# Audio tower on one core: row buffers four deep, weight units regrouped, two biases as one-row matmuls

**Profile.** The page is one execution under the profiler, slowest core; times in us unless marked ns, Lnnn a source line. Parts: engine busy times, 40 slices in busy tenths (PEclk is TensorE's granted clock), DMA queues, the critical chain, the costliest instruction groups (busy, mean ns, idle before and its releaser), DMA issues.

```text
span 1022.3 us, 26646 instructions
## 1 busy us (share of the span) xinstructions
PE 931.6 (91%) x7954; PEld 906.2 (89%) x7954; DVE 858.4 (84%) x1821; ACT 627.9 (61%) x1467; POOL 284.4 (28%) x221
## 2 busy tenths in 40 slices
PE   6898841589999999999999999999999999999985
PEld 5677731489999999999999999999999999999974
DVE  3888877588888888888888888888888888888954
ACT  1443530477766677777776667777777666777631
POOL 3167778001223121112212222222222222112213
PEclk9999965699999999999999999999999999999998
DMA  8899992741000100000015785200000000100001
GB/s 335 321 334 358 342 348 79 272 164 33 11 11 10 13 10 13 10 10 10 10 31 175 218 251 165 57 12 10 10 10 10 10 10 10 13 13 10 6 3 11
DMA packets 57223, 95.36 MB, mean 93 GB/s; under 512 B 9256, under 2 KB 38920, under 8 KB 57064
## 3 DMA queue, kind: packets, MB, share of 16 engines
q1 hardware_dynamic: 42440, 86.56, 24.5%
q0 software_dynamic: 14752, 8.44, 6.0%
HBM read 267.40 MB, written 32.82 MB: 294 GB/s over the span
## 4 chain that ended last, share of the span: by engine, by line
PE 82%; POOL 6%; DVE 4%; issue 3%; DMA 2%; ACT 1%; SPq 1%; POOLq 0%; DVEq 0%
PE bank L1061 51%; PE bank L1073 26%; POOL routed L648 6%; PE bank L383 1%; DMA xr<-routed 1%; PE bank L1050 1%; POOL rstd L620 1%; DMA wg<-wgate 1%; PE bank L408 0%; ACT xn L528 0%; DVE wst L349 0%; PE bank L413 0%; DVE feat_mid L1449 0%; PE bank L478 0%; DVE feat_mid L1443 0%
## 5 line engine op out<-in xcount | busy, mean ns | idle before, releaser
L1061 PE MATMUL bank<-feat_in,wb 128*128 128x128 f32 x4752 | 543.9, 276 | 5.4 <-DVE feat_in L1403 4.2
L1061 PEld LDWEIGHTS bank<-feat_in,wb 128*128 128x128 f32 x4752 | 538.3, 193 | 5.9 <-DVE feat_in L1403 4.5
L1073 PE MATMUL bank<-wb,feat_mid 128*128 128x128 f32 x2376 | 278.4, 276 | 9.4 <-DVE feat_mid L1449 9.4
L1073 PEld LDWEIGHTS bank<-wb,feat_mid 128*128 128x128 f32 x2376 | 272.5, 193 | 10.0 <-DVE feat_mid L1449 10.0
L1246 POOL DMA_INDIRECT out<-ye,tag x66 | 140.3, 2126 | 474.0 <-ACT ye L1182 442.5
L1155 ACT ACTIVATE g<-bank 128x256 f32<-128x256 f32 x66 | 25.3, 383 | 233.3 <-PE bank L1061 233.3
L1443 DVE SCALAR_TENSOR_TENSOR feat_mid<-u_mid,p_mid 128x256 f32<-128x256 f32 x264 | 94.5, 420 | 2.3
L648 POOL DMA_INDIRECT routed<-rows,pos x64 | 82.8, 1294 | 25.2 <-issue 18.9
L1254 POOL DMA_DIRECT2D tag<-routed x66 | 37.0, 560 | 185.8 <-DMA out<-ye,tag 174.7
L1123 ACT ACTIVATE dist_mid<-u_mid 128x256 f32<-128x256 f32 x264 | 87.4, 404 | 0.5 <-DVE u_mid L1411 0.5
L1429 DVE TENSOR_TENSOR a_mid<-a_mid,m_mid 128x1024 f32<-128x1024 f32 x66 | 80.7, 1223 | 0.5 <-ACT a_mid L1173 0.5
(11 more groups left out here) (133 smaller groups left out, 940.6 us busy)
## 6 DMA issues: line engine op xcount, KB each, us to landing
wb<-w_scaled SPq DMA_DIRECT2D x390, 512.0 KB
wst<-wraw SPq DMA_DIRECT2D x48, 576.0 KB, 8.0
wb<-wbase SPq DMA_DIRECT2D x396, 64.0 KB
w_scaled<-wst SPq DMA_DIRECT2D x42, 512.0 KB, 7.6
xr<-routed SPq DMA_DIRECT2D x66, 64.0 KB, 1.8
xs<-x SPq DMA_DIRECT2D x8, 250.0 KB, 5.6
out<-h SPq DMA_DIRECT2D x8, 234.0 KB
tag<-routed POOLq DMA_DIRECT2D x66, 1.0 KB, 1.9
```

The costliest lines, as they stand in the source:

```text
L1061: mm = pe.matmul(hid_ps[p][k // 2][:, k % 2, :], wb[k][:, c, :], feat_in[p][:, c, :], start=(c == 0), stop=(c == KC - 1))
L1073: mm = pe.matmul(y_ps[p], feat_mid[p][:, c, f, :], wb[4 + f][:, c, :], start=(f == 0 and c == 0), stop=(f == 1 and c == KC - 1))
```

**Timings so far.**

- median of three runs: 1026.51 us (1024.75 to 1028.21)
- profiled execution, its own time: 1024.31 us
- its span: 1022.3 us
- busy PE / DVE / ACT / GpSimd: 931.6 / 858.4 / 627.9 / 284.4 us
- PE waits for rows `xr` (L1050): 28.8 us, 3 times, longest 25.3
- PE waits for `am` (L449): 5.9 us, 8 times
- window 114 to 128 us: PE / DVE busy, DMA share: 12.15 / 12.46 us of 14, 0.99
- window 300 to 400 us: PE / DVE busy, DMA share: 100.00 / 89.44 us of 100, 0.08

**Task.**

```python
h = _L0_tok_ref(x, L0_tok_kernel, L0_tok_bias)            # 32 x 117 x 128
# attention on layernorm(h)
k = x @ Wk + bk; v = x @ Wv + bv; q = x @ Wq + bq
mem = q_t @ state; state = 0.9 * state + 0.1 * outer(k_t, v_t)   # per token t
h = h + mems @ Wo + bo
# experts on xt = layernorm(h)
def kan_linear(x, base_w, spline_w, scaler, grid):
    base = jax.nn.silu(x) @ base_w.T
    sb = b_splines(x, grid)
    return base + jnp.einsum('nic,oic->no', sb, spline_w * scaler[..., None])
topw, sel = jax.lax.top_k(xt @ gate_w.T, 2)               # topw: softmax of the two
for i in range(8):                                        # h1, h2: 128 -> 256, last: 256 -> 128
    ey = kan_linear(kan_linear(xt, w1[i]) * kan_linear(xt, w2[i]), w3[i])
    out = out + gi[:, None] * ey
h = h + out
```

**Patch.** Rows: `xr` has four buffers instead of two, and SyncE issues the load of tile t+3 instead of t+2 at tile t; the loops of PE and SyncE are unrolled by four. Weight units: the steps now have 3, 3, 3, 4, 4, 4, 4, 4, 4, 3 of them, at other places in DVE's order; the units from 36 on are worked behind a semaphore that GpSimd increments after its last scatter, and SyncE handles them from tile 1 on. Biases: that of v and that of the output enter PSUM as matmuls of one row of ones with the bias repeated four times; `v` is copied by ACT, and `hb` falls away. GpSimd waits for two semaphores ahead of the scatters instead of six.

```diff
-WPS = 4
...
+XR = 4
+IN_STEPS = (3, 3, 3, 4, 4, 4, 4, 4, 4, 3)
...
-        hb = [sb(f"hb{p}", [S, GB, D]) for p in range(2)]
...
-        xr = [sb(f"xr{p}", [TS, D]) for p in range(2)]
+        xr = [sb(f"xr{p}", [TS, D]) for p in range(XR)]
...
         def sp_weights(sp, it):
 
-            for n in range(it * WPS, min(it * WPS + WPS, NWG)):
+            for n in range(sum(IN_STEPS[:it]), sum(IN_STEPS[:it + 1])):
...
         def dve_weight(dve, it, i):
 
-            if it * WPS + i < NWG:
-                dve_unit(dve, it * WPS + i)
+            dve_unit(dve, sum(IN_STEPS[:it]) + i)
...
+            pe.matmul(v_ps, const("ones", 1)[:, 0:S], bvo[0:1].unsqueeze(1).broadcast_to([1, GB, D]),
+                      start=True, stop=False, skip_group_check=True)
             for b in range(GB):
-                mm = pe.matmul(v_ps[:, b, :], xnT[p][:, b * S:(b + 1) * S], wvo[:], start=True, stop=True)
+                mm = pe.matmul(v_ps[:, b, :], xnT[p][:, b * S:(b + 1) * S], wvo[:], start=False, stop=True,
+                               skip_group_check=True)
             mm.then_inc(s["v_done"], 1)
...
+            pe.wait_ge(s["kT_ready"], g + 1)
+            pe.matmul(o_ps, const("ones", 1)[:, 0:S], const("b_o", 1).unsqueeze(1).broadcast_to([1, GB, D]),
+                      start=True, stop=False, skip_group_check=True)
             pe.wait_ge(s["am_ready"], g + 1)
             pe.wait_ge(s["v_ready"], g + 1)
             for b in range(GB):
-                mm = pe.matmul(o_ps[:, b, :], am[p][:, b, :], v[p][:, b, :], start=True, stop=True)
+                mm = pe.matmul(o_ps[:, b, :], am[p][:, b, :], v[p][:, b, :], start=False, stop=True,
+                               skip_group_check=True)
             mm.then_inc(s["o_done"], 1)
...
             if due(g - 1):
-                act.wait_ge(s["hb_ready"], g - 1)
+                act.wait_ge(s["h_ready"], g - 1)
...
+        def act_v(act, g):
+
+            if not 0 <= g < NG:
+                return
+            p = g % 2
+            act.wait_ge(s["v_done"], g + 1)
+            if due(g - 1):
+                act.wait_ge(s["o_done"], g - 1)
+            nc.scalar.activation(v[p][:], v_ps, ACT.Copy).then_inc(s["v_ready"], 1)
 
...
                 pool.wait_ge(s["pos_ready"], g + 1)
-                pool.wait_ge(s["gate1_ready"], g + 1)
-                pool.wait_ge(s["gate2_ready"], g + 1)
-                pool.wait_ge(s["x2_ready"], g + 1)
                 pool.wait_ge(s["x2_copied"], g + 1)
-                pool.wait_ge(s["ids_ready"], g + 1)
...
-        def dve_hb(dve, g):
-
-            if not 0 <= g < NG:
-                return
-            p = g % 2
-            dve.wait_ge(s["y_biased"], g + 1)
-            ob = const("b_o", S).unsqueeze(1).broadcast_to([S, GB, D])
-            nc.vector.scalar_tensor_tensor(hb[p][:], y[p][:], 0.0, ob, ALU.max, ALU.add
-                                           ).then_inc(s["hb_ready"], 1)
-
...
-        def dve_v(dve, g):
-
-            if not 0 <= g < NG:
-                return
-            p = g % 2
-            dve.wait_ge(s["v_done"], g + 1)
-            if due(g - 1):
-                dve.wait_ge(s["o_done"], g - 1)
-            if not due(g):
-                dve.wait_ge(s["bvo_ready"], 1)
-            nc.vector.tensor_tensor(v[p][:], v_ps, bvo[:].unsqueeze(1).broadcast_to([S, GB, D]),
-                                    ALU.add).then_inc(s["v_ready"], 1)
-
...
-            nc.vector.tensor_tensor(h2[p][:], o_ps, hb[p][:], ALU.add).then_inc(s["h2_ready"], 1)
+            nc.vector.tensor_tensor(h2[p][:], o_ps, h[p][:], ALU.add).then_inc(s["h2_ready"], 1)
...
-            def load_rows(t, p):
-                if due(t - 1):
-                    sp.wait_ge(s["xT_done"], t - 1)
+            def load_rows(t, q):
+                if due(t - XR + 1):
+                    sp.wait_ge(s["xT_done"], t - XR + 1)
                 r = sp.value_load(tile_row[0:1, bass.ds(t, 1)], min_val=0, max_val=NE * REG)
-                sp.dma_start(xr[p][:], routed[bass.ds(r, TS), 0:D]).then_inc(row_loaded[p], 16)
+                sp.dma_start(xr[q][:], routed[bass.ds(r, TS), 0:D]).then_inc(row_loaded[q], 16)
 
...
-            load_rows(0, 0)
-            load_rows(1, 1)
-            load_rows(2, 0)
-            for n in range(NWG, 44):
-                sp_unit(sp, n)
+            for t in range(XR):
+                load_rows(t, t)
...
-            for t in range(8):
-                if t > 0:
-                    load_rows(t + 2, t % 2)
-                    if t > 3:
-                        last_blocks(t - 3)
-                    sp_expert_stored(sp, t)
-                    first_blocks(t)
-                if t == 1:
-                    for n in range(44, NWB):
-                        sp_unit(sp, n)
-            with sp.Fori(4, NT // 2 - 1) as j:
-                for p in range(2):
-                    load_rows(j * 2 + p + 2, p)
-                    last_blocks(j * 2 + p - 3)
-                    first_blocks(j * 2 + p)
-            last_blocks(NT - 5)
-            first_blocks(NT - 2)
-            last_blocks(NT - 4)
-            first_blocks(NT - 1)
+            units = {1: range(36, 43), 2: range(43, 46), 3: range(46, 47), 4: range(47, 48)}
+            for t in range(1, 8):
+                load_rows(t + 3, (t + 3) % XR)
+                if t > 3:
+                    last_blocks(t - 3)
+                sp_expert_stored(sp, t)
+                first_blocks(t)
+                for n in units.get(t, ()):
+                    sp_unit(sp, n)
+            with sp.Fori(2, NT // 4 - 1) as j:
+                for q in range(4):
+                    load_rows(j * 4 + q + 3, (q + 3) % XR)
+                    last_blocks(j * 4 + q - 3)
+                    first_blocks(j * 4 + q)
+            for t in range(NT - 6, NT):
+                if t + 3 < NT:
+                    load_rows(t + 3, (t + 3) % XR)
+                last_blocks(t - 3)
+                first_blocks(t)
             for t in range(NT - 3, NT):
...
-            def turn_x(t, p):
-                pe.wait_ge(row_loaded[p], nth(t, p))
+            def turn_x(t, p, q):
+                pe.wait_ge(row_loaded[q], 4 * (t - q) + 16)
                 if due(t - 1):
                     pe.wait_ge(s["u_in_ready"], t - 1)
-                pe.transpose(xT_ps[p], xr[p][:], const("ident")).then_inc(s["xT_done"], 1)
+                pe.transpose(xT_ps[p], xr[q][:], const("ident")).then_inc(s["xT_done"], 1)
 
             def hidden(t, p):
...
                 act_q(act, it - 1)
+                act_v(act, it - 1)
                 act_e2(act, it - 2)
...
             pool_rows(pool, NG - 1, 0, GB * TOPK)
+            pool.sem_inc(s["rows_issued"], 1)
             pool.wait_ge(s["zeros_sent"], 32)
...
             for it in range(NSTEP):
                 dve_shift2(dve, it - 2)
                 dve_weight(dve, it, 0)
-                dve_weight(dve, it, 1)
                 if it == 1:
                     dve_window_scale(dve, 1)
                 dve_y(dve, it)
                 dve_ids(dve, it - 2)
                 dve_h(dve, it)
-                dve_v(dve, it - 1)
                 dve_logits(dve, it - 2)
                 dve_max(dve, it - 2)
                 dve_am(dve, it - 1)
+                if IN_STEPS[it] == 4:
+                    dve_weight(dve, it, 1)
                 dve_index(dve, it - 2)
                 dve_hot(dve, it - 2)
-                if it > 0:
-                    dve_weight(dve, it, 2)
                 dve_stats1(dve, it)
                 dve_moments1(dve, it)
+                dve_weight(dve, it, IN_STEPS[it] - 2)
                 dve_h2(dve, it - 1)
                 dve_stats2(dve, it - 1)
                 dve_shift1(dve, it)
@@ -1310,10 +1298,7 @@
                 dve_place(dve, it - 2)
                 dve_gates(dve, it - 2)
                 dve_rows(dve, it - 2)
-                dve_hb(dve, it)
-                if it == 0:
-                    dve_weight(dve, it, 2)
-                dve_weight(dve, it, 3)
+                dve_weight(dve, it, IN_STEPS[it] - 1)
 
 
...
-            for n in range(NWG, 44):
+
+            dve.wait_ge(s["rows_issued"], 1)
+            for n in range(NWG, 43):
                 dve_unit(dve, n)
             cubes_in(0, 0)
             bases_in(0)
             left_in(0, 0)
             right_in(0, 0)
             tile_step(0, 0)
-            for n in range(44, NWB):
+            for n in range(43, 46):
                 dve_unit(dve, n)
             for t in range(1, 4):
                 tile_step(t, t % 2)
+                if 45 + t < NWB:
+                    dve_unit(dve, 45 + t)
             with dve.Fori(2, NT // 2 - 1) as j:
                 tile_step(j * 2, 0)
                 tile_step(j * 2 + 1, 1)
```

(20 more changed lines are left out.)

**Effect.** Change in run time: +2.6%.

The changed kernel takes 1053.4 us (1052.77 to 1053.68), the kernel before 1026.0 us in the same runs: a ratio of 1.0264, interval 1.0245 to 1.0283. It is 27 us slower, outside the predicted range.

What follows compares the result with a forecast made beforehand. Token-stage steps of about 15.4 us were held by two nearly equal loops, GpSimd's eight scatters and the DVE/PE loop; later PE is busy without gaps. Terms -9.0 - 1.5 + 9.0 = -1.5 us gave 1024.5 us, range 1017 to 1031.

Steps and rivals of the forecast that it cites:

- The token stage becomes about 9 us longer.: Token stage: 6.4 us for v's bias and 7.2 us for weight units, less about 4.6 us absorbed, lengthen it about 9 us.
- The direct terms: Token stage: v's bias on PE, 6.4 us over steps 1 to 8; extra weight units, 7.2 us over steps 3 to 8.
- 1.2 us of DVE's time: Steps 3 to 8: two weight units between am and shift instead of one, 1.2 us more each, 7.2 us.
- the 4.6 that were taken off as absorbed: Steps 3 to 7 were partly held by scatters, against a 14.4 us DVE/PE loop: about 4.6 us of added time absorbed.
- The bias of v costs 0.8 us a step, the output's hides in PE's wait for the mask.: PE, steps 1 to 8: v's bias, a 468-column matmul ahead of the scores, adds 6.4 us; the output's bias adds nothing.
- Holding the late units behind the scatters takes 9.0 us off the chain.: End of token stage: units 36 to 42 wait until scatters are issued, so the 9.98 us scatter shortens, 9.0 us gained.
- The row load's 2.81 us wait goes, less something for SyncE's stores: 1.5 us gained.: First tiles: PE's 2.81 us row wait goes, but SyncE's unit stores can hold up tile 2's blocks; 1.5 us gained.
- From then on nothing changes.: After the first tiles: PE is busy without gaps, and nothing there changes.
- The strongest way to the other side, 1031 us,: DVE/PE loop already binding in every step and unit stores stalling tile 2: all 13.6 us count against 9.0 gained, 1031 us.

**Why the prediction was wrong.**

The forecast was 1024.5 us, a gain of 1.5; the kernel took 1053.4, a loss of 27.

**The main cause: the matrix engine PE runs much of each step of the token stage at half its clock, behind a new gap of 0.9 us.** The change moved one of DVE's weight units (1.22 us) between the attention mask and the expert search. PE then idles 0.88 us for the search's result, the granted clock goes from 2.4 to 1.2 GHz, and the 30 convolution passes behind it take 8.1 us instead of 4.45; the steps grow from 15.5 to 20.6 us. With the unit alone put back the kernel was 0.56% slower than before instead of 2.64%. With that unit alone moved in the kernel before, it was 1.24% slower. And with the unit left where it was and a useless matmul put into the gap, the clock stayed at 2.4 GHz, four steps took 66.6 us instead of 82.4 (62.0 before), and the loss halved to 1.30%, though PE had more to do. The two new matmuls of one row in each step have a part in it: with the biases back on DVE and the unit still moved, the loss was 0.92%, and with both put back 0.42%. Either one alone adds 0.1 to 0.5 points to that; together they add 2.2.

The Trainium skill ("TensorE: Matmul & The Clock Gate", section "HAM oscillation — how this bites in real kernels") describes matmul bursts with waits of some 3 to 5 us between them, after each of which the next burst starts at the low clock. The trace agrees in the pattern: the clock is at 0.50 behind PE's waits for the search, and nowhere from 60 to 140 us once the wait was filled. It differs in the length of the waits, which here are 0.88 us, and the measurement decides.

Point by point:

- *"The token stage becomes about 9 us longer."* Right in kind, and the step that failed. The direct terms were of the right size: with the useless matmul holding the clock the steps took 16.6 us against 15.5 before, 4.5 us over the four from group 3 to 7, and the steps ahead of group 3 grew by 3.4 us. But every duration in the sum was one at 2.4 GHz. The delay of the search's result `chosen` was counted as 1.2 us of DVE's time and never as idle time of PE, and the clock had no term at all; that term is worth 15.9 us in four steps. The stage became 28.1 us longer. Two smaller things were off. The power for the first norm, on GpSimd, takes 1.94 instead of 1.05 us in each of these steps, as a weight unit now runs beside it; no term had it, and how much of the 1.1 us it makes was not tested. And five steps at 15.5 instead of 14.4 us have room for 5.5 us, not for the 4.6 that were taken off as absorbed.
- *The bias of v costs 0.8 us a step, the output's hides in PE's wait for the mask.* Each takes 1.04 us (512 columns, not 468), and the wait for the mask was 0.74 us. With the unit in its old place they cost about 3 us in all, and nothing from group 3 to 7. Beside the moved unit they cost far more, 1.7% of the time.
- *Holding the late units behind the scatters takes 9.0 us off the chain.* Wrong: 1.4 us. The semaphore that GpSimd increments after its last scatter lets DVE start at 197.59 us, before that scatter even begins at 198.04. So seven units in a row block the last scatter for 8.43 us, as eight had blocked the last but one for 9.98. With DVE held until the rows had landed, the scatter took 0.97 us and tile 0 began 5.9 us sooner, counted from that scatter. The forecast had taken the gate for what its name says.
- *The row load's 2.81 us wait goes, less something for SyncE's stores: 1.5 us gained.* The wait went, but the stores of seven units ahead of tile 2's blocks make PE wait 5.12 us there, and DVE stands 4.82 us for unit 46, whose load is behind them. The first tiles lost 2.3 us.
- *From then on nothing changes.* Right: PE is busy 100 of 100 us in every window from 300 to 900 us in both.
- *The strongest way to the other side, 1031 us,* added up the direct terms only. With the unit put back, that is about where the kernel lands (0.56% slower); the low clock behind the unit took it to 1053.

What stays open is how much idle time, after which work, makes the clock fall. The kernel before has a gap of 0.74 us ahead of the attention output in each step and kept its clock in most of them. With the unit put back the clock fell twice with no gap in the 11 us ahead. And with the biases on DVE PE waited longer for the search than in the changed kernel (8.7 us in all against 7.3), yet its clock over 60 to 140 us was higher, 0.87 against 0.79. That the low clock is the loss is shown; that the gap alone brings it is not.

**What to carry to other kernels.**

Moving work off the busiest engine or spreading it out is not free where another engine waits in between: before placing a filler unit, ask which engine stands idle while it runs, and on TensorE (PE in the profile) price the idle time by the clock that is granted behind it, as the windows of the profile show it. A matmul that nobody reads can be cheaper than a gap: here 1 us of it per step took 4 us off the step. And a semaphore incremented behind a DMA in an engine's program says that the engine's program has come by, not that the DMA is issued or has landed; check in the trace which of the three the waiting engine got.

**What the runs showed of the hardware.**

- DVE's weight units (two operands, both in SBUF), back to back, hold GpSimd's indirect scatter for as long as they run: 8.43 us beside seven of 1.22 us, 9.98 us beside eight, 0.97 us alone. Single units between other work cost a scatter at most about 1 us. The Trainium skill ("SBUF — State Buffer", section "Who interferes with whom") states that a DVE instruction with two SBUF inputs contends with a GpSimd instruction that reads SBUF; by that rule the trace agrees, if the scatter's offsets count as such a read.
- GpSimd's own arithmetic is slower beside such a unit, too: the power on 117x4 takes 1.01 to 1.07 us, and 1.91 to 1.94 us where a weight unit runs beside it (94.02 in the changed kernel). It lies between the norm's statistics and its shift in each step.
- A one-row matmul costs PE what a full one of its columns costs: 1.11 us for 1x512, against 1.02 us for the 128-row filler of the same 512 columns.
- Losses through the clock are not additive: the changed kernel loses 0.42% without the moved unit and the bias matmuls, 0.56% with the matmuls alone, 0.92% with the unit alone, and 2.64% with both. In the kernel before, a unit moved alone costs 1.24%.
